# A GPTQ feed-forward on eight cores: the minimum ahead of one-hots, x2's statistics ahead of group two, tables and picks turned elsewhere, words issued behind ctx

## The chip, the cores and the metric

One Trainium2 chip, eight cores. Each core runs the same program on one of the eight batch entries (128 rows of 512 features) and shares no data with the others; the weights are the same on all. The time is the device time of the slowest core, in microseconds.

## The reference

```python
sim = softmax(ctx @ ln(x).T / sqrt(128), axis=0)                        # axis 0: rows of ctx
x = x + tanh(g_xattn) * sim @ ctx
W[k, n] = scales[g_idx[k], n] * (w4[k, n] - (z4[g_idx[k], n] + 1))     # three matrices
h = silu(ln(x) @ Wg) * (ln(x) @ Wu)                                     # 512 -> 1376
out = x + tanh(g_ffn) * h @ Wd                                          # 1376 -> 512
```

Here ln has no weights. The matrices are stored as 4-bit words, eight to an int32, with scales and zero points for groups of 128 rows (4 groups for gate and up, 10 for down). g_idx gives the group of each row and is an input: the kernel looks every row's scales up by it.

## The kernel before, in words

Everything is in SBUF at once, and each engine has its own written order. The engines are tied by semaphores only, so that a wait in one engine's list holds back all that stands behind it in that list.

**Front.** SP (L246 to L253) issues ctx, x, the tables (scales, indices, constants), the first words, the zeros, the words of two more chunks and the down words. VectorE takes the statistics of ctx and x. TensorE transposes both, forms the scores and turns scale tables. VectorE's `one_hots` (L373) turns group indices into 0/1 columns. Its minimum over the scores (L487) gives the bias for Exp on ScalarE (L613). TensorE turns the one-hots (L752), VectorE copies them as `pick_gu` (L489). x2's transpose is built in PSUM from x_neg (L756) and from ctx_neg times probs (L766); ScalarE copies it (`copy_x2T`, L583).

**Weights.** Gate and up have three chunks of columns (352, 512, 512), each with four tiles of 128 rows: 24 tiles, `JOBS`. Eleven down tiles follow, 35 in all, four to a group. For a group, TensorE looks up scales (`gather_group`, L678: a one-hot pick times a turned table, into four PSUM banks). VectorE forms three of the four weights (`weight`, L408: unpacked byte minus 8, times scale). The fourth is GpSimd's (`form`, L270, for tiles 7, 11, ... 31): ScalarE copies its scales (`copy_scales`) and its centred words (`centre_words`) for it. `unpack` (L395) shifts and masks the words. `project(j)` (L698) is the matmul of x2 with tile j, in float32: two passes in the trace for each call. A gather group waits until the weights of the group before it are formed, as their banks are used again.

**Tables.** A table is a bf16 transpose of scale columns split in three parts (`to_turn`; GpSimd places two parts, VectorE the third in `last_parts`, L390). Slots 0 and 1 belong to chunk 0, 2 and 3 to chunk 1, 4 and 5 to chunk 2, slot 6 to down. `turn_tables` (L664) turns them, `copy_table` (L557) and `copy_two_tables` (L561) copy them to SBUF. Zero points go another way: VectorE unpacks them (L421, L423), GpSimd scales and places them (L314 to L329), TensorE turns them (L796), and `zeros_part` (L706) adds their share from the row sums of x2.

**Hidden.** `pool_ln2` is a chain of four small GpSimd instructions (L337 to L344) behind x2's statistics (`bn_stats(2)`); it gives the scale of ScalarE's `gate_tanh` (L590). VectorE's `gate` (L428) and `form_hidden` (L436) follow. TensorE transposes hidden (`turn_hidden`, L713), ScalarE copies it (L595), `down_half` (L719) multiplies by the down weights. Between gather group 5 and project(16), TensorE turns the picks for down (L824), which ScalarE copies (L634), and the down zeros (L829).

What sets the order around the change: the lists as written. GpSimd's list is: scale parts of the tables, zeros, form(0), down zeros, form(1), the pool_ln2 chain, form(2), and the rest. It is not changed. The order of VectorE's middle, as it is before:

```python
            for n in (0, 1, 2, 3):
                weight(n)
            unpack(words[0][:, 1, :], words_loaded[0])
            unpack_zeros()
            for n in (4, 5, 6):
                weight(n)
            dve.wait_ge(valued, 1)
```

## Time and profile before

| | us |
|---|---|
| median of 3 runs (lowest, highest) | 56.45 (56.34, 57.18) |
| the profiled execution | 56.31 |
| its span on the slowest core (core 2) | 54.8 |
| spans of all cores | 54.1 to 54.8 |
| TensorE busy in the span | 47.9 (87%) |
| VectorE, ScalarE, GpSimd busy | 35.6, 21.7, 20.9 |
| transfers, share of 16 DMA engines | 21.4% for the loads, all in the first third |

A span is measured from a core's first to its last instruction; the time of an execution also holds what lies around it. In the rows, PE is TensorE's matmuls, PEld its weight loads, DVE VectorE, ACT ScalarE, POOL GpSimd, SPq the queue of the sync engine. Idle time in square brackets is that just ahead of an instruction, with what ended it.

### The profile page before, as it was taken

How to read it: one execution, taken by the hardware profiler on the slowest of the kernel's cores; microseconds unless marked ns; L12 is line 12 of the kernel's file. 1: busy time of each engine (PE TensorE's matmuls, PEld its weight loads, DVE VectorE, ACT ScalarE, POOL GpSimd, SP SyncE). 2: the span in 40 equal slices, each digit the busy share in tenths (PEclk: the TensorE clock that was granted, in tenths of full speed). 3: DMA queues.
4: the chain of work that ended last, by engine and by line, in shares of the span. 5: the costliest groups of instructions: out<-in, count | busy, mean ns of one | idle time of the engine just before them, and what ended most of it. 6: DMA issues, size and time to landing. Idle time of an engine off the chain costs nothing.

```text
span 54.8 us, 990 instructions; the slowest of 8 cores (54.1 to 54.8 us)
## 1 busy us (share of the span) xinstructions
PE 47.9 (87%) x242; PEld 28.5 (52%) x242; DVE 35.6 (65%) x76; ACT 21.7 (40%) x42; POOL 20.9 (38%) x51
## 2 busy tenths in 40 slices
PE   1998857987999989999959979999999999999900
PEld 1666746674547645242225434236238788888600
DVE  0017677899668599989989999979379391001240
ACT  0904835472424599244293094069540004001000
POOL 3795299900469916268200547006217000000000
PEclk9999999999999999999999999999999999999999
DMA  0489899988200000000000000000000000000024
GB/s 0 109 268 166 247 298 305 305 290 305 84 0 0 18 0 0 0 0 0 0 6 0 0 0 0 0 0 0 0 12 0 0 0 0 0 0 0 0 67 125
DMA packets 1589, 3.57 MB, mean 65 GB/s; under 512 B 176, under 2 KB 816, under 8 KB 1456
## 3 DMA queue, kind: packets, MB, share of 16 engines
q1 hardware_dynamic: 1440, 3.44, 21.4%
q10 hardware_dynamic: 144, 0.07, 0.4%
q8 instruction: 2, 0.03, 0.2%
q14 instruction: 3, 0.02, 0.2%
HBM read 3.25 MB, written 0.26 MB: 64 GB/s over the span
## 4 chain that ended last, share of the span: by engine, by line
PE 63%; DVE 12%; DMA 9%; issue 7%; SPq 1%; DVEq 1%; ACT 1%; ACTq 0%
PE psum L698 30%; PE psum L719 17%; DMA table_words<-tables_in 9%; DVE w L408 4%; PE psum L675 3%; DVE words L395 3%; PE psum L713 3%; PE psum L756 2%; PE psum L671 2%; PE psum L664 2%; PE psum L780 2%; DVE hot_gu L376 1%; DVE hidden L436 1%; PE psum L796 1%; ACT pick_down L634 1%
## 5 line engine op out<-in xcount | busy, mean ns | idle before, releaser
L698 PE MATMUL psum<-w,x2T 128*128 128x512 f32 (+2 forms) x48 | 21.3, 565 | 0.8 <-ACT pick_down L634 0.4
L698 PEld LDWEIGHTS psum<-w,x2T 128*128 128x128 f32 x48 | 8.2, 191 | 7.6 <-issue 6.8
L408 DVE SCALAR_TENSOR_TENSOR w<-words,psum 128x512 f32<-128x512 uint8 (+1 forms) x19 | 10.9, 620 | 1.3 <-PE psum L675 1.2
L719 PE MATMUL psum<-w_down,hiddenT 128*128 128x266 f32 (+1 forms) x40 | 9.5, 386 | 0.0
L719 PEld LDWEIGHTS psum<-w_down,hiddenT 128*128 128x128 f32 x40 | 7.3, 190 | 1.8 <-issue 0.7
L416 DVE SCALAR_TENSOR_TENSOR w_down<-down_words,psum 128x512 f32<-128x512 uint8 (+1 forms) x9 | 5.6, 682 | 2.5 <-PE psum L671 2.5
L270 POOL TENSOR_TENSOR w<-pool_words,pool_scales 128x512 f32<-128x512 bf16 (+1 forms) x5 | 5.7, 1136 | 2.6 <-ACT pool_scales L567 2.6
L567 ACT ACTIVATE pool_scales<-psum 128x512 f32<-128x512 f32 (+1 forms) x7 | 4.0, 573 | 4.1 <-PE psum L675 3.1
L273 POOL TENSOR_TENSOR w_down<-pool_words,pool_scales 128x512 f32<-128x512 bf16 x2 | 2.3, 1164 | 5.5 <-ACT pool_scales L567 5.5
L656 PE MATMUL psum<-const-bfloat16-1.0 128*128 128x256 bf16 x14 | 3.1, 414 | 1.1 <-PEq L101 1.1
L595 ACT ACTIVATE hiddenT<-psum 128x512 f32<-128x512 f32 (+1 forms) x3 | 1.7, 561 | 5.7 <-PE psum L713 5.6
L395 DVE TENSOR_SCALAR words<-words,table_words 128x512 int32<-128x512 int32 (+1 forms) x6 | 3.7, 645 | 0.0
L579 ACT ACTIVATE pool_words<-words 128x512 bf16<-128x512 uint8 (+1 forms) x5 | 3.0, 597 | 1.2 <-DVE words L395 1.2
L354 DVE BATCH_NORM_STATS2 stats<-ctx 128x6 f32<-128x512 f32 x1 | 0.7, 694 | 3.9 <-DMA ctx<-ctx_in 3.9
L561 ACT ACTIVATE table<-psum 128x1024 bf16<-128x1024 bf16 x2 | 2.0, 1023 | 2.4 <-PE psum L664 2.4
L656 PEld LDWEIGHTS psum<-const-bfloat16-1.0 128*128 128x128 bf16 x14 | 1.9, 141 | 1.9 <-issue 1.1
L542 DVE COPY hidden<-psum 128x10 f32<-128x10 f32 x1 | 0.2, 169 | 4.1 <-PE psum L719 4.1
L664 PE MATMUL psum<-ident_b,to_turn 128*128 128x128 bf16 x26 | 2.1, 219 | 0.6 <-DVE to_turn L390 0.6
L664 PEld LDWEIGHTS psum<-ident_b,to_turn 128*128 128x128 bf16 x26 | 1.6, 98 | 1.8 <-issue 1.7
L557 ACT ACTIVATE table<-psum 128x384 bf16<-128x384 bf16 (+1 forms) x3 | 1.6, 518 | 2.2 <-PE psum L664 2.2
L590 ACT ACTIVATE tanh_g<-psum,small 128x512 f32<-128x512 f32 (+1 forms) x3 | 1.9, 638 | 1.2 <-POOL small L344 1.2
L713 PEld LDWEIGHTS psum<-ident,hidden 128*128 128x128 f32 x11 | 1.3, 141 | 2.1 <-issue 2.0
(116 smaller groups left out, 66.1 us busy)
## 6 DMA issues: line engine op xcount, KB each, us to landing
words<-words_in SPq DMA_DIRECT2D x2, 512.0 KB, 7.4
down_words<-down_in SPq DMA_DIRECT2D x1, 1024.0 KB, 10.7
words<-words_in SPq DMA_DIRECT2D x1, 352.0 KB, 6.3
ctx<-ctx_in SPq DMA_DIRECT2D x1, 256.0 KB, 2.8
x<-x_in SPq DMA_DIRECT2D x1, 256.0 KB, 3.6
table_words<-tables_in SPq DMA_DIRECT2D x1, 130.5 KB, 5.1
zq<-zeros_in SPq DMA_DIRECT2D x1, 128.0 KB, 6.2
out<-y SPq DMA_DIRECT2D x1, 128.0 KB, 1.8
```

The lines of the kernel that those rows point to most:

```text
L270: pool.tensor_tensor(w_gu[c][gu][:, t, 0:WIDTH[c]], pool_words[:, k, 0:WIDTH[c]], pool_scales[:, k, 0:WIDTH[c]], ALU.mult).then_inc(pool_f ...
L273: pool.tensor_tensor(down_weight(n - GU_JOBS), split(pool_words[:, k, :]), split(pool_scales[:, k, :]), ALU.mult).then_inc(pool_formed, 1)
L395: dve.tensor_scalar(tile, tile, table_words[:, shift:shift + 1], table_words[:, C_NIBBLES:C_NIBBLES + 1], ALU.logical_shift_right, ALU.bit ...
L408: dve.scalar_tensor_tensor(out=w_gu[c][gu][:, t, 0:WIDTH[c]], in0=byte(words[c][:, gu, :], t), scalar=-CENTRE, in1=gather_bank(n)[:, 0:WID ...
L416: dve.scalar_tensor_tensor(out=down_weight(i, rows), in0=split(byte(down_words[0:rows, slot, :], t)), scalar=-CENTRE, in1=split(gather_ban ...
L567: act.activation(pool_scales[:, k, 0:width], gather_bank(n)[:, 0:width], ACT.Copy).then_inc(pool_scales_copied, 1)
L579: act.activation(pool_words[:, k, 0:width], source, ACT.Copy, bias=-CENTRE).then_inc(pool_words_centred, 1)
L656: pe.matmul(psum[:, 7, 0:2 * P], nc.const_aps.tensor(1.0, [P, P], BF16), nc.const_aps.tensor(1.0, [P, 2 * P], BF16), start=True, stop=True)
L664: mm = pe.transpose(table_ps[slot][:, b * P:(b + 1) * P], to_turn[:, u, :, :].rearrange("p j r -> p (j r)"), ident_b[:, :])
L698: mm = pe.matmul(psum[:, acc_bank[c][gu], 0:width], x2T[:, t, :], w_gu[c][gu][:, t, 0:width], start=(t == 0), stop=(t == KT - 1), skip_gro ...
L713: mm = pe.transpose(turn_ps[c][:, t * P:(t + 1) * P], hidden[:, FIRST_DOWN[c] + t, :], ident[:, :])
L719: return pe.matmul(down_ps[half][:, 0:width], hiddenT[:, i, :] if stationary is None else stationary, w_down[:, i, at:at + width], start=( ...
```

## The change

On SP, the first words are issued only when ctx has landed. All loads behind them are issued later with them.

On VectorE, the minimum over the scores comes ahead of `one_hots`; the pick copy goes to ScalarE, behind Exp. The third part of the long scales is placed behind weights 0 to 3. x2's statistics come behind one unpacking of chunk 1, ahead of weight 8; the second unpacking comes behind weight 10. `gate(0)` and `form_hidden(0)` come ahead of chunk 2's unpackings, one of which goes behind `down_one_hots`.

On ScalarE, tables 2 and 3 are copied together, then table 6 alone, then 4 and 5. `centre_words` and `copy_scales` of tiles 3 and 4 change places with other copies, and the copy of the down picks comes behind both of tile 4's.

On TensorE, the picks' transposes stand between two halves of x_neg's matmuls. Table 2 is turned with table 3, ahead of x2's matmul; table 6 has semaphores of its own. The waits for the one-hot columns of w and for weight 0 come ahead of that for x2T. The sums' transpose and project(6) change places, and so do the zeros' transposes and project(7). The down picks and zeros are turned behind project(17), in bank 1 for the picks, with a wait for gate(1); the copy of the picks is waited for behind project(19).

```diff
@@ -177,9 +177,9 @@
...
         halves = [psum[:, bank].bitcast(BF16).rearrange("p (s n) -> p s n", s=2) for bank in range(6)]
-        table_ps = [halves[4][:, 0], halves[3][:, 0], halves[3][:, 1], halves[1][:, 0], halves[1][:, 1], halves[3][:, 0], halves[3][:, 1]]
+        table_ps = [halves[4][:, 0], halves[3][:, 0], halves[1][:, 0], halves[1][:, 1], halves[3][:, 0], halves[3][:, 1], halves[1][:, 0]]
         pick_gu_ps = halves[5][:, 0, 0:2 * P]
-        pick_down_ps = halves[2][:, 0, 0:3 * P]
+        pick_down_ps = halves[1][:, 0, 0:3 * P]
         zero_table_ps = halves[3]
@@ -246,6 +246,7 @@
...
             sp.dma_start(table_words[:, :], tables_in).then_inc(tables_loaded, 16)
+            sp.wait_ge(ctx_loaded, 16)
             sp.dma_start(words[0][:, :, :], words_in[0]).then_inc(words_loaded[0], 16)
@@ -459,10 +460,6 @@
...
-            def unpack_chunk(c):
-                for gu in range(2):
-                    unpack(words[c][:, gu, :], words_loaded[c])
-
             dve.wait_ge(ctx_loaded, 16)
@@ -480,14 +477,11 @@
...
             group_step(2)
-            one_hots()
...
             dve.tensor_scalar(scored_neg[:, :], score_ps, score_scale, None, ALU.mult, ALU.min, accum_out=exp_bias).then_inc(bias_made, 1)
-            dve.wait_ge(hot_turned, 1)
-            dve.tensor_copy(pick_gu[:, :, :], pick_gu_ps.rearrange("p (m k) -> p m k", m=2)).then_inc(pick_copied, 1)
-            last_parts(long_units, long_cols, scales_placed)
+            one_hots()
             dve.wait_ge(exp_made, 1)
@@ -496,6 +490,7 @@
...
                 weight(n)
+            last_parts(long_units, long_cols, scales_placed)
             unpack(words[0][:, 1, :], words_loaded[0])
@@ -503,23 +498,26 @@
...
             widen_sums()
-            unpack_chunk(1)
+            unpack(words[1][:, 0, :], words_loaded[1])
+            dve.wait_ge(x2_made, 1)
+            bn_stats(2, x2[:, :])
+            bn_aggr(2)
             weight(8)
...
             sum_split(2)
-            bn_stats(2, x2[:, :])
-            bn_aggr(2)
+            unpack(words[1][:, 1, :], words_loaded[1])
             for n in (12, 13, 14):
                 weight(n)
-            unpack_chunk(2)
             gate(0)
             form_hidden(0)
+            unpack(words[2][:, 0, :], words_loaded[2])
             for n in (16, 17, 18):
...
             down_one_hots()
+            unpack(words[2][:, 1, :], words_loaded[2])
             gate(1)
@@ -611,14 +609,17 @@
...
             act.activation(probs[:, :], scored_neg[:, :], ACT.Exp, bias=exp_bias, scale=-1.0, accum_out=exp_sum).then_inc(exp_made, 1)
+            act.wait_ge(hot_turned, 1)
+            act.activation(pick_gu[:, :, :], pick_gu_ps.rearrange("p (m k) -> p m k", m=2), ACT.Copy).then_inc(pick_copied, 1)
             copy_table(1)
-            copy_table(2)
             copy_x2T(0)
...
             centre_words(0)
-            copy_two_tables(3, 1)
-            copy_two_tables(5, 3)
+            copy_two_tables(2, 1)
+            act.wait_ge(down_table_turned, 1)
+            act.activation(table[:, 6, :], table_ps[6], ACT.Copy).then_inc(down_table_copied, 1)
+            copy_two_tables(4, 3)
             centre_words(1)
@@ -626,14 +627,14 @@
...
             gate_tanh(0)
-            centre_words(3)
             copy_scales(3)
             gate_tanh(1)
+            centre_words(3)
             copy_hidden(0)
+            copy_scales(4)
+            centre_words(4)
             act.wait_ge(hot_down_turned, 1)
             act.activation(pick_down[:, :, :], pick_down_ps.rearrange("p (c k) -> p c k", c=3), ACT.Copy).then_inc(pick_down_copied, 1)
-            centre_words(4)
-            copy_scales(4)
             act.wait_ge(down_zeros_turned, 1)
@@ -662,7 +663,7 @@
...
                         mm = pe.transpose(table_ps[slot][:, b * P:(b + 1) * P], to_turn[:, u, :, :].rearrange("p j r -> p (j r)"), ident_b[:, :])
-                mm.then_inc(table_turned, len(slots))
+                mm.then_inc(*((down_table_turned, 1) if slots == (6,) else (table_turned, len(slots))))
@@ -680,7 +681,10 @@
...
                     pe.wait_ge(pool_scales_copied, sum(n < GROUPS * group for n in POOL_TILES))
-                pe.wait_ge(table_copied, min(group, 6) + 1)
+                if group < 6:
+                    pe.wait_ge(table_copied, group + 1)
+                else:
+                    pe.wait_ge(down_table_copied, 1)
                 for n in range(GROUPS * group, min(GROUPS * (group + 1), TILES)):
@@ -693,7 +697,8 @@
...
                 c, gu, t = JOBS[j]
-                wait_formed(j)
+                if j:
+                    wait_formed(j)
                 width = WIDTH[c] + (SUMS if (c, gu) == (0, 0) else 0)
@@ -747,19 +752,17 @@
...
             turn_tables((1,))
-            pe.wait_ge(hot_made, 1)
-            for gu in range(2):
-                mm = pe.transpose(pick_gu_ps[:, gu * P:(gu + 1) * P], hot_gu[:, gu, :, :].rearrange("p t r -> p (t r)"), ident_b[:, :])
-            mm.then_inc(hot_turned, 1)
             pe.wait_ge(x_centred, 1)
...
                           skip_group_check=True)
+                if t == 1:
+                    pe.wait_ge(hot_made, 1)
+                    for gu in range(2):
+                        mm = pe.transpose(pick_gu_ps[:, gu * P:(gu + 1) * P], hot_gu[:, gu, :, :].rearrange("p t r -> p (t r)"), ident_b[:, :])
+                    mm.then_inc(hot_turned, 1)
             pe.wait_ge(pick_copied, 1)
             gather_group(0)
-            pe.wait_ge(table_copied, 2)
-            pe.wait_ge(scales_placed, 3)
-            turn_tables((2,))
             pe.wait_ge(ctx_centred, 1)
@@ -768,34 +771,37 @@
...
+            pe.wait_ge(sum_hot_made, 1)
+            wait_formed(0)
             pe.wait_ge(x2T_copied, 1)
-            pe.wait_ge(sum_hot_made, 1)
             project(0)
...
             project(3).then_inc(summed, 1)
-            pe.wait_ge(table_copied, 3)
+            pe.wait_ge(scales_placed, 3)
+            turn_tables((2, 3))
             pe.matmul(x2_ps, probs[:, :], ctx[:, :], start=True, stop=True).then_inc(valued, 1)
-            turn_tables((3, 4))
             project(4)
             project(5)
+            pe.wait_ge(down_scales_placed, 3)
+            pe.wait_ge(table_copied, 4)
             pe.wait_ge(x2_made, 1)
-            pe.wait_ge(down_scales_placed, 3)
-            turn_tables((5, 6))
+            turn_tables((6,))
+            turn_tables((4, 5))
             gather_group(2)
+            project(6)
             pe.wait_ge(sums_copied, 2)
-            pe.wait_ge(table_copied, 5)
+            pe.wait_ge(down_table_copied, 1)
             pe.transpose(turned_sums_ps, sums_wide[:, :, :, :, :].rearrange("p c m r g -> p (c m r g)"), ident[:, :]).then_inc(sums_turned, 1)
-            project(6)
-            pe.wait_ge(table_copied, 7)
+            project(7)
+            pe.wait_ge(table_copied, 6)
             pe.wait_ge(zeros_placed, 3 * len(COMBO_RUNS))
...
             mm.then_inc(zeros_turned, 1)
-            project(7)
@@ -818,8 +824,10 @@
...
             gather_group(5)
+            project(16)
+            project(17)
             pe.wait_ge(hot_down_made, 1)
-            pe.wait_ge(gated_made, 1)
+            pe.wait_ge(gated_made, 2)
             for c in range(3):
@@ -829,11 +837,9 @@
...
-            pe.wait_ge(pick_down_copied, 1)
-            project(16)
-            project(17)
             project(18)
             project(19)
+            pe.wait_ge(pick_down_copied, 1)
             gather_group(6)
```

## Rows read from the trace of the kernel before

**Rows 1.** Spans and mean granted TensorE clock of the cores.
```profile
core 2: 54.8 us, clock 1.000
...
core 5: 54.4 us, clock 1.000
```

**Rows 2.** The page's chain that ended last, by line, share of the span.
```profile
PE psum L698 30%; PE psum L719 17%; DMA table_words<-tables_in 9%; DVE w L408 4%; PE psum L675 3%; DVE words L395 3%; PE psum L713 3%; PE psum L756 2%; PE psum L671 2%; PE psum L664 2%; PE psum L780 2%; DVE hot_gu L376 1%; DVE hidden L436 1%; PE psum L796 1%; ACT pick_down L634 1%
```

**Rows 3.** The same chain in order of time: start us, us, what.
```profile
1.97 5.07 DMA table_words<-tables_in
...
12.38 0.23 issue
...
16.58 0.45 PE psum L664 x8
```

**Rows 4.** The page's groups: busy us, mean ns | idle before, releaser.
```profile
L698 PE MATMUL psum<-w,x2T 128*128 128x512 f32 (+2 forms) x48 | 21.3, 565 | 0.8 <-ACT pick_down L634 0.4
...
L408 DVE SCALAR_TENSOR_TENSOR w<-words,psum 128x512 f32<-128x512 uint8 (+1 forms) x19 | 10.9, 620 | 1.3 <-PE psum L675 1.2
```

**Rows 5.** Timeline of core 2, front: start us, us, engine, line, operation.
```profile
2.44 0.43 SPq L249 DMA_DIRECT2D words<-words_in  x1
...
3.92 0.69 DVE L354 BATCH_NORM_STATS2 stats<-ctx 128x6 f32<-128x512 f32 x1 [3.92 <-DMA ctx<-ctx_in]
...
7.13 0.29 DVE L476 TENSOR_TENSOR scale_left<-table_words 128x128 f32<-128x128 f32 x1 [0.50 <-DMA table_words<-tables_in]
...
8.31 0.65 DVE L376 TENSOR_TENSOR hot_gu<-index,table_words 128x256 bf16<-128x256 f32 x1
...
9.33 0.40 ACT L613 ACTIVATE probs<-scored_neg,small 128x128 f32<-128x128 f32 x1 [0.15 <-DVE scored_neg L487]
...
10.51 0.43 DVE L495 TENSOR_SCALAR probs<-probs,small,tanhs 128x128 f32<-128x128 f32 x1 [0.18 <-DVE small L492]
...
12.61 1.45 PE L698 MATMUL psum<-w,x2T 128*128 128x360 f32 x4 [0.39 <-DVE w L408]
```

**Rows 6.** The page's DMA issues: KB each, us from issue to landing.
```profile
words<-words_in SPq DMA_DIRECT2D x1, 352.0 KB, 6.3
```

**Rows 7.** Timeline of core 5, front, ScalarE and TensorE.
```profile
8.66 0.49 ACT L557 ACTIVATE table<-psum 128x384 bf16<-128x384 bf16 x1 [1.09 <-PE psum L664]
9.05 0.39 ACT L613 ACTIVATE probs<-scored_neg,small 128x128 f32<-128x128 f32 x1
...
12.05 0.84 PE L698 MATMUL psum<-w,x2T 128*128 128x360 f32 x2 [0.39 <-DVE w L408]
```

**Rows 8.** Timeline of core 2, from the zeros to the transposes of hidden.
```profile
14.35 0.30 POOL L314 TENSOR_SCALAR z_float<-z 128x128 f32<-128x128 int32 x1 [3.33 <-DVE z L423]
...
16.69 0.69 DVE L504 TENSOR_TENSOR x<-psum,x 128x512 f32<-128x512 f32 x1 [0.80 <-PE psum L780]
...
18.24 1.03 POOL L270 TENSOR_TENSOR w<-pool_words,pool_scales 128x352 f32<-128x352 bf16 x1
...
20.09 0.55 PE L796 MATMUL psum<-ident_b,zeros_to_turn 128*128 128x128 bf16 x7 [0.19 <-ACT table L561]
...
23.42 0.19 POOL L337 TENSOR_SCALAR small<-moments 128x1 f32<-128x1 f32 x1 [1.20 <-DVE moments L358]
...
25.30 1.80 DVE L395 TENSOR_SCALAR words<-words,table_words 128x512 int32<-128x512 int32 x2
...
25.34 0.55 ACT L590 ACTIVATE tanh_g<-psum,small 128x352 f32<-128x352 f32 x1 [1.22 <-POOL small L344]
...
26.72 1.13 PE L698 MATMUL psum<-w,x2T 128*128 128x512 f32 x2
...
27.78 0.58 DVE L436 SCALAR_TENSOR_TENSOR hidden<-gated,small,psum 128x352 f32<-128x352 f32 x1 [0.25 <-DVE gated L428]
...
28.51 0.52 PE L713 MATMUL psum<-ident,hidden 128*128 128x128 f32 x3 [0.66 <-DVE hidden L436]
```

**Rows 9.** Timeline of core 2, TensorE at project(16).
```profile
32.19 3.67 PE L698 MATMUL psum<-w,x2T 128*128 128x512 f32 x8 [0.40 <-ACT pick_down L634]
```

4 lines of the change are left out of this document (2 added, 2 removed).

## The prediction

> **What bounds the kernel now.** I read the cores first [rows 1]: core 2 is the slowest with a span of 54.8 us, at full granted clock. The profiled execution took 56.31 us, so 1.5 us lie around the span; the median of the runs shown is 56.45, or 0.14 above it. Then the page's chain of waits [rows 2]: project's matmuls hold 30% of the span and down_half's 17%, both on TensorE, and the transfer of the tables 9%. In order of time [rows 3] the chain shows 5.07 us of that transfer, and 0.23 us of issue just before the first project matmul. Then the groups [rows 4]: 48 passes of project (two to each of the 24 calls) are busy for 21.3 us and idle for only 0.8. From the first project matmul on TensorE is therefore the bound, and each hole in its stream costs its full length. The timeline gives the holes: one before the zero tables' transposes, one before the first transposes of hidden [rows 8], one before project(16) [rows 9]. Idle time as printed is less than the hole, since a pass is drawn to the end of its drain: 0.565 on the mean, while 48 passes cover 21.3 us, which is 0.44 from one to the next [rows 4]. So a stream that could go on goes on 0.1 to 0.2 before the drawn end, and I add that to each idle time. In front of the first project matmul (I call its start P) the bound is a chain of single instructions, and it is not equally long on every core: P is 12.61 on core 2 and 12.05 on core 5 [rows 5, 7].
>
> **Front: the words issued once ctx is there.** On core 2 the tables' transfer runs from 1.97 to 7.04, the first words are issued at 2.44, and VectorE sits idle for 0.50 until the tables are there [rows 3, 5]. On core 5 no such wait is on the way. With the words kept back until ctx is there (VectorE begins on it at 3.92 on core 2 [rows 5]), the tables have only ctx and x ahead of them. I count the 0.50 as won on core 2 and as nothing on core 5. The price: the words are issued 1.5 us later (3.95 for 2.44), and so are all transfers behind them on SP's queue (zeros, two chunks of words, down words). First words: issue to landing was 6.3 us [rows 6], so 10.25 at worst, and 9.5 if the transfer profits from starting closer to its issue. VectorE asks for them right behind probs, which is then at 9.5 + 0.4. At worst 0.35 us of wait on VectorE. The other transfers have more air: chunk one is unpacked behind x2, which starts at 16.69 [rows 8], some 6 us later.
>
> **Front: the minimum ahead of one-hot columns.** The one-hots take 0.65 (8.31 to 8.96), and the score's minimum and Exp stand behind them; Exp starts at 9.33 [rows 5]. Moved behind the minimum, they free at most 0.65. But ScalarE must copy table 0 first: on core 5 this copy starts at 8.66 and Exp follows at 9.05 with no idle time [rows 7]. There nothing is won. On core 2 I take 0.2 (between 0 and 0.65, nearer to core 5's zero). Behind Exp, VectorE had the pick copy and the long scales' third part before the reciprocal. The first now lies on ScalarE and the second behind four weights, so probs, 1.18 us behind Exp on core 2, comes about 0.3 earlier there (0.06 on core 5, whose gap is nearly the bare chain). The cost: the picks' transposes wait for one-hots that end about 0.4 later. TensorE fills that with two of the four x_neg blocks, ScalarE copies the pick right behind Exp, and the first gathers start about 0.3 later. They are needed by the first weight, which waits for the unpacking of the words anyway. The contexts' matmuls queue behind those gathers: between -0.1 and +0.15 against the probs; I take 0.
>
> **Front: waits moved ahead.** Of the waits ahead of project(0), only the one for x2T stays behind the point where x2T comes. The 0.23 of issue [rows 3] is the queue working through what follows. I count 0.2 on every core.
>
> **Front, sum.** Core 2: 0.50 + 0.2 + 0.3 + 0.2 = 1.2, P = 11.4. Core 5: 0.06 + 0.2 = 0.27, P = 11.8. The slowest core is what counts, and it becomes core 5. From 12.61 to 11.8 is 0.8.
>
> **Middle: tables and zeros.** All times now relative to P. Table 2 was turned before P, in TensorE's spare time. Now tables 2 and 3 are turned together behind project(3): 4 blocks more; 8 of them hold TensorE for 0.45 [rows 3], so +0.23. x2's matmul stands behind these 8 blocks, so x2 comes at P + 4.5 instead of P + 4.1 [rows 8]; tables 4 to 6 wait for it and come when project(4) and (5) end, P + 5.4: x2 is made at P + 5.2, no new stall. The hole ahead of the zeros' transposes (TensorE waited for the copy of two tables; 0.19 idle, 0.35 with the drain) goes, since project(7) stands in it: -0.35. But project(7) needs GpSimd's first tile. GpSimd made its zeros and this tile from 14.35 to 19.27, 4.92 us [rows 8]. The zeros' unpacking now has the long scales' third part ahead (+0.45) and starts on VectorE with the same four weights ahead, so z_float starts at P + 2.4 (it was P + 1.74), the tile is done at P + 7.3, and TensorE is there at P + 7.3: +0.1. Net of this part: 0.
>
> **Middle: x2's statistics ahead of group two.** The statistics of x2 are read by a chain on GpSimd that starts at 23.42 = P + 10.8 and ends in the tanh at 25.34, 1.92 us later [rows 8]. In the new order VectorE makes x2 (P + 4.5, 0.6), the sums (0.3), one unpacking (0.5), then bn_stats and bn_aggr (1.0): ready at P + 6.9. The chain does not start at once, however: GpSimd forms its second tile first (an estimate of 1.2, from its first, the last 1.0 of the 4.92 above, with 352 of 512 columns), whose scales and words come from ScalarE behind its table copies (2 and 3 until P + 4.7, 6 until 6.6, 4 and 5 until 7.6, then 0.5 each), at P + 8.7. So the chain starts at P + 9.9 and the tanh at P + 11.9 (it was P + 12.73). On VectorE gate(0) waited behind two unpackings (25.30 to 27.1, 1.8 us); these are moved behind form_hidden and apart. Group 3's weights end at P + 12.7, gate takes 0.5, the wait between 0.25, hidden 0.58: hidden is made at P + 14.1 (it was P + 15.76). TensorE reaches its transposes at P + 14.9. In before project(13)'s two passes start at 26.72 and, at 0.43 each, are through at 27.6; the transposes start at 28.51 (0.66 idle as drawn). That hole goes whole: -0.9. What is late next is nothing within 0.75 us. The first unpacking, 0.5, then stands ahead of weights 16 to 18 (1.9): they end at P + 16.4, and the gathers that need them are due at P + 17.1 (14.9 + 0.4 for the transposes + 4 passes).
>
> **Middle: picks for down.** TensorE turned the picks and the zeros' blocks and then waited for ScalarE's copy. The row of project(16), at 32.19, has 0.40 idle for it, 0.6 with the drain [rows 9]. Now project(16) and (17) stand ahead, (18) and (19) behind (3.4 us in all), and the copy is wanted only by gather group 6. ScalarE has 1.7 us for a copy of 0.5: -0.6. The new wait is for gate(1) (the picks now lie in its bank): VectorE ends it at P + 18.0, TensorE asks at P + 19.2. If this cover were gone, each 0.1 late would cost 0.1. ScalarE's moved copies (scales 3 and 4, words 3 and 4) feed GpSimd tiles that are wanted 1 us and more later: 0.
>
> **Does VectorE keep up?** It is the next engine: 620 ns for each of 19 weights [rows 4]. From P + 14 to P + 25 it has no idle time in my walk. From weight 18 at P + 16.4: down one-hots 0.5, an unpacking 0.5, gate(1) 0.6 (P + 18.0), three weights 1.9, hidden 0.7, four down unpackings 2.25, weights 24 to 26 1.9: P + 24.7. TensorE from P + 17.1: a gather group 0.3, four projects 3.4, picks and zeros' blocks 0.7, gathers and zeros' part 0.6, project(20) 0.9, transposes 0.5, two projects 1.7: P + 25.2. 0.5 to spare. After that everything is paced by TensorE alone, as before.
>
> **Sum.** Middle: 0 - 0.9 - 0.6 = -1.5 on every core. Core 5: 54.4 - 0.27 - 1.5 = 52.6; core 2: 54.8 - 1.2 - 1.5 = 52.1. The slowest span falls from 54.8 to 52.6, the execution from 56.31 to 54.1, and 0.1 more against the median: **54.2 us**.
>
> **Rivals.**
> A. The holding back does not bring the tables earlier. For it: the tables were issued ahead of the words. Against it: the words follow by only 0.47, and core 5 has the same issues and no wait. Then core 2 keeps its 0.50 wait, P = 11.9, and is again the slowest: 54.8 - 0.7 - 1.5 = 52.6. The sum is the same within 0.1; with Exp's 0.2 and probs' 0.3 lost as well, P is 12.4 and the time 54.7 us. The Trainium skill (DMA: Bandwidth & Descriptors, Queues, rings and completion order) says that each DMA engine takes the descriptors of a ring in their order; by that, words issued behind the tables cannot go ahead of them, and this rival holds. No run so far shows single rings.
> B. The middle gives back half: GpSimd's first tile, or the second and with it the chain behind x2's statistics, or VectorE without slack comes up to 0.8 late. All of them hang on the first words: with a landing of 10.8 on a late core (a later ctx, 6.3 behind it), weights and zeros shift by up to 0.9. Gain 2.2 - 0.9 = 1.3, and 0.4 less at a VectorE point: 55.5 us, within 2%.
> C. Slower: the first words land late. On the slowest core a landing up to 10.3 is free; beyond it the first weights, the zeros' unpacking and GpSimd's first tile all move, and project(7) with them, one for one. The gain of 2.2 is eaten at 12.5; a landing at 13.9 costs 1.4: 57.8 us. For it: 1.5 us later issue, and a full DMA queue behind. Against it: they were issued ahead of the large transfers and still are.
>
> **How the numbers follow.** Forecast (53.4 to 54.9) 0.63; A's worse form 0.14 (54.7); B 0.19 (55.5); C 0.04 (57.8). About 2% (1.13 us) is what a measurement of this kernel tells from no change. Faster by over 2% (under 55.3): forecast and A, and a quarter of B, 0.82. Same 0.14, slower 0.04. The range goes down by 0.8 (Exp's 0.65 in full, and no wait for project(7)) and up to B: 53.4 to 55.6.
>
> **What would show it.** Right: no wait on the tables' transfer over 0.1 us on any core; P under 12 on the slowest; no idle time before the transposes of hidden, and none before project(16); TensorE without holes over 0.2 us from P on; the time from P to the end shorter by 1.5 us. Wrong: VectorE idle on the words' transfer; project(7) waiting for GpSimd by more than 0.3; TensorE waiting for weight 18 or 26; P unchanged on most cores and at 12.6 on the slowest; or a granted clock under full in the front, where a new hole lies between x_neg's blocks.

## The result, and the profile after

The changed kernel takes 54.48 us (median of 4 runs, 54.35 to 55.92) against 56.81 for the kernel before beside it (56.34 to 57.63). The ratio is 0.961, with a 95% interval of 0.948 to 0.973. The longest execution of each kernel was over 1.5% above its shortest, and the ratio leaves these two out; without them the medians are 54.46 and 56.45. The profiled execution took 54.46 us with a slowest span of 52.9. The forecast was 54.2 us and a span of 52.6.

The cores [rows 1 of before: 54.8 on core 2]:

```profile
core 1: 52.9 us, clock 1.000
...
core 5: 52.4 us, clock 1.000
...
core 7: 52.9 us, clock 0.998
```

All eight lie between 52.4 and 52.9; before, between 54.1 and 54.8. From the page, the chain by line, two groups (busy us, mean ns | idle before) and two DMA issues (us to landing) [rows 2, 4, 6]:

```profile
PE psum L703 38%; PE psum L724 18%; DMA ctx<-ctx_in 6%; PE psum L676 4%; PE psum L665 3%; DVE stats L355 3%; PE psum L718 2%; PE psum L757 2%; PE psum L672 2%; PE psum L785 2%; PE psum L711 1%; PE psum L769 1%; PE psum L837 1%; ACT x2T L581 1%; PE psum L803 1%
...
L703 PE MATMUL psum<-w,x2T 128*128 128x512 f32 (+2 forms) x48 | 21.6, 567 | 0.2 <-ACT x2T L581 0.2
...
L409 DVE SCALAR_TENSOR_TENSOR w<-words,psum 128x512 f32<-128x512 uint8 (+1 forms) x19 | 10.9, 622 | 1.2 <-PE psum L676 0.7
...
words<-words_in SPq DMA_DIRECT2D x1, 352.0 KB, 4.1
...
table_words<-tables_in SPq DMA_DIRECT2D x1, 130.5 KB, 3.1
```

The tables' transfer has left the chain (9% before), project's share is 38% for 30%, and the idle time ahead of its 48 passes is 0.2 us for 0.8. The first words land 4.1 us behind their issue instead of 6.3: at 8.4, for 8.7 before, though issued 1.85 us later. Over all cores they land at 7.2 to 8.9, before at 7.9 to 9.1. The tables take 3.1 us instead of 5.1. Each figure is that of the slowest core of its execution.

Timeline of core 1, front [rows 5, 7]:

```profile
4.29 0.33 SPq L250 DMA_DIRECT2D words<-words_in  x1
4.31 0.69 DVE L355 BATCH_NORM_STATS2 stats<-ctx 128x6 f32<-128x512 f32 x1 [4.31 <-DMA ctx<-ctx_in]
...
6.57 0.28 DVE L473 TENSOR_TENSOR scale_left<-table_words 128x128 f32<-128x128 f32 x1
...
7.89 0.35 DVE L483 TENSOR_SCALAR_CACHE_REDUCE scored_neg<-psum,small 128x128 f32<-128x128 f32 x1 [0.26 <-PE psum L749]
...
8.17 0.71 DVE L377 TENSOR_TENSOR hot_gu<-index,table_words 128x256 bf16<-128x256 f32 x1
...
8.38 0.49 ACT L555 ACTIVATE table<-psum 128x384 bf16<-128x384 bf16 x1 [1.04 <-PE psum L665]
...
8.76 0.39 ACT L611 ACTIVATE probs<-scored_neg,small 128x128 f32<-128x128 f32 x1
...
9.40 0.38 ACT L613 ACTIVATE pick_gu<-psum 128x256 bf16<-128x256 bf16 x1
...
9.69 0.35 DVE L489 TENSOR_SCALAR probs<-probs,small,tanhs 128x128 f32<-128x128 f32 x1 [0.18 <-DVE small L486]
...
10.03 0.33 PE L676 MATMUL psum<-table,pick_gu 32*128 32x352 bf16 x4 [0.23 <-ACT pick_gu L613]
...
11.63 1.45 PE L703 MATMUL psum<-w,x2T 128*128 128x360 f32 x4 [0.18 <-ACT x2T L581]
```

No wait for the tables stands ahead of scale_left. Exp follows ScalarE's copy of table 0 with no idle time. The first project matmul, P, is at 11.63; over the eight cores P is 11.2 to 11.64, where before it was 11.75 to 12.61. The middle of core 1 [rows 8], and then TensorE at project(16) [rows 9]:

```profile
13.79 0.30 POOL L315 TENSOR_SCALAR z_float<-z 128x128 f32<-128x128 int32 x1 [2.91 <-DVE z L424]
...
16.21 0.69 DVE L499 TENSOR_TENSOR x<-psum,x 128x512 f32<-128x512 f32 x1 [0.88 <-PE psum L785]
...
17.64 0.85 POOL L271 TENSOR_TENSOR w<-pool_words,pool_scales 128x352 f32<-128x352 bf16 x1
...
19.61 0.55 PE L803 MATMUL psum<-ident_b,zeros_to_turn 128*128 128x128 bf16 x7
...
20.95 0.69 DVE L454 SCALAR_TENSOR_TENSOR sum_left<-sum_left,table_words 128x128 f32<-128x128 bf16 x1
...
21.58 0.19 POOL L338 TENSOR_SCALAR small<-moments 128x1 f32<-128x1 f32 x1
...
22.21 0.40 PE L676 MATMUL psum<-table,pick_gu 32*128 32x512 bf16 x4 [0.27 <-issue]
...
23.85 0.55 ACT L588 ACTIVATE tanh_g<-psum,small 128x352 f32<-128x352 f32 x1 [0.47 <-POOL small L345]
...
25.33 0.58 DVE L437 SCALAR_TENSOR_TENSOR hidden<-gated,small,psum 128x352 f32<-128x352 f32 x1 [0.25 <-DVE gated L429]
...
26.96 0.49 PE L718 MATMUL psum<-ident,hidden 128*128 128x128 f32 x3
```

```profile
29.43 1.98 PE L703 MATMUL psum<-w,x2T 128*128 128x512 f32 x4
```

The hole ahead of the zeros' transposes (19.61), that ahead of the transposes of hidden (26.96) and that ahead of project(16) (29.43) are gone. There is a new one: gather group 3, at 22.21, with 0.27 idle as drawn. It begins at P + 10.58, where P is the start of the first project matmul; in before it began at P + 10.32 with no idle time.

| distance, us | before, core 2 | changed, core 1 |
|---|---|---|
| P | 12.61 | 11.63 |
| P to the transposes of hidden | 15.90 | 15.33 |
| the transposes of hidden to the end of down_half | 23.57 | 23.01 |
| the end of down_half to the end of the span | 2.69 | 2.95 |

The last line holds the stores; on the other cores of before it was 2.7 to 3.0, so core 2 was at the short end.

Held against the forecast, P on the slowest core is 11.64 and not 11.8. From P to the end of the span the cores need 41.2 us on the mean, for 42.35 before: 1.15 us less, where the forecast had 1.5.

### The profile page after: what moved, and what is told of

Read it like the earlier page. It is cut to its first block, busy times and chain, and to the rows that moved or that the text cites. A ratio compares the mean times of both kernels' runs of the same rounds, so it can differ in the third digit from the quotient of the medians.

```text
span 52.9 us, 991 instructions; the slowest of 8 cores (52.4 to 52.9 us)
## 1 busy us (share of the span) xinstructions
PE 47.6 (90%) x242; PEld 28.9 (55%) x242; DVE 33.9 (64%) x75; ACT 21.8 (41%) x43; POOL 20.8 (39%) x51
## 4 chain that ended last, share of the span: by engine, by line
PE 76%; DMA 6%; DVE 5%; issue 4%; POOL 1%; ACT 1%; DVEq 1%; ACTq 0%; POOLq 0%
PE psum L703 38%; PE psum L724 18%; DMA ctx<-ctx_in 6%; PE psum L676 4%; PE psum L665 3%; DVE stats L355 3%; PE psum L718 2%; PE psum L757 2%; PE psum L672 2%; PE psum L785 2%; PE psum L711 1%; PE psum L769 1%; PE psum L837 1%; ACT x2T L581 1%; PE psum L803 1%
## 5 line engine op out<-in xcount | busy, mean ns | idle before, releaser
L396 DVE TENSOR_SCALAR words<-words,table_words 128x512 int32<-128x512 int32 (+1 forms) x6 | 3.1, 513 | 0.0
L676 PE MATMUL psum<-table,pick_gu 32*128 32x512 bf16 (+1 forms) x24 | 2.2, 361 | 0.5 <-issue 0.3
L676 PEld LDWEIGHTS psum<-table,pick_gu 32*128 32x128 bf16 x24 | 0.7, 91 | 3.6 <-issue 3.5
L437 DVE SCALAR_TENSOR_TENSOR hidden<-gated,small,psum 128x512 f32<-128x512 f32 (+1 forms) x3 | 2.1, 689 | 0.3 <-DVE gated L429 0.3
## 6 DMA issues: line engine op xcount, KB each, us to landing
table_words<-tables_in SPq DMA_DIRECT2D x1, 130.5 KB, 3.1
```

Source lines behind the costliest of these rows:

```text
L396: dve.tensor_scalar(tile, tile, table_words[:, shift:shift + 1], table_words[:, C_NIBBLES:C_NIBBLES + 1], ALU.logical_shift_right, ALU.bit ...
L676: pe.matmul(gather_bank(n)[:, 0:WIDTH[c]], pick_gu[rows, gu, :], table[rows, 2 * c + gu, 0:WIDTH[c]], start=True, stop=True, tile_position ...
```

## The experiments

"Time" is the median, and "ratio" is that to the kernel before, which ran beside each group of experiments at 56.6 to 56.8 us; "P to hidden" is the distance from the first project matmul to the transposes of hidden, 15.32 or 15.33 on every core of the changed kernel. Most ratios are known to within 0.01, or 0.5 us. Smaller effects rest on distances in the traces, and each run has one profiled execution.

**1. The hold taken away.**

```diff
-            sp.wait_ge(ctx_loaded, 16)
             sp.dma_start(words[0][:, :, :], words_in[0]).then_inc(words_loaded[0], 16)
```

> The changed kernel with one wait less: SP issues the first words without waiting for ctx, as before the change. Theory (the hold shortens the tables' transfer where the words would share it): on some cores the tables need 4 to 5 us from issue to landing instead of 3.0 to 3.9, on the slowest of these VectorE waits up to 0.5 us for them again, and the slowest core's first project matmul comes at about 12.0 instead of 11.64; span 53.2 instead of 52.9, time +0.3 to +0.5 us. Rival (ring order, the words never stood in the tables' way): landing of the tables unchanged, no wait, time equal within 0.1 us. Either way the first words land earlier than in the changed kernel (issue at 2.4 instead of 4.3).

55.07 us, ratio to before 0.967 (0.957 to 0.977), 0.6 above the changed kernel. The tables land 3.8 to 5.8 us behind their issue on the eight cores; in the profiled execution of the changed kernel it is 3.0 to 3.9. On core 6, from its DMA issues and its timeline:

```profile
table_words<-tables_in SPq DMA_DIRECT2D x1, 130.5 KB, 5.8
```

```profile
7.86 0.29 DVE L472 TENSOR_TENSOR scale_left<-table_words 128x128 f32<-128x128 f32 x1 [1.10 <-DMA table_words<-tables_in]
```

VectorE waits 1.10 us there, P is at 12.53 and the core is the slowest, 53.6 us.

One pair of executions overstates this. Twelve profiled executions have the hold or, in experiment 3, a longer one: that of the changed kernel and those of experiments 2 to 9. On their 96 cores the tables take 2.9 to 5.1 us, 3.7 on the mean, and the timelines draw a wait for them on 11 cores. On the 16 cores without the hold they take 3.4 to 5.8 us, 4.35 on the mean, with a wait on 5. So the hold makes the late tables rarer and does not end them. An example is core 7 of the second kernel of experiment 5, whose front is that of the changed kernel:

```profile
6.96 0.29 DVE L473 TENSOR_TENSOR scale_left<-table_words 128x128 f32<-128x128 f32 x1 [0.86 <-DMA table_words<-tables_in]
```

That wait cost little: P is at 11.62 there, 4.66 behind scale_left, where it is 5.06 on most cores whose tables were in time. The words do, on the mean, lengthen transfers that were issued ahead of them, x too: it needs 3.5 and 3.6 us on the mean of the eight cores without the hold, and 3.2 to 3.4 in each of the twelve executions with it.

**2. The hold alone, on the kernel before.**

The edit is the line that experiment 1 takes out, put into the kernel before.

> The kernel before with the hold alone added: the first words wait for ctx. Theory (the hold is worth what the tables' lateness costs the slowest core): the tables land 3.0 to 3.9 us behind their issue, no core waits 0.1 us for them, the slowest core's first project matmul comes at 12.0 to 12.1 instead of 12.61, time 0.4 to 0.6 us below the kernel before, ratio about 0.99. Rival (the later words take back what the tables win): ratio 1.00 or over.

55.93 us, ratio 0.992 (0.988 to 0.996): about 0.4 us, between 0.2 and 0.7. The tables need 3.0 to 4.1 us with no wait on any core. P is 12.05 on the slowest core for 12.61, 11.49 on the best for 11.75, and 11.75 for 12.03 on the mean. So the hold gains most on the worst core, and some 0.3 us on the others as well.

**3. Words later still.**

```diff
-            sp.wait_ge(ctx_loaded, 16)
+            sp.wait_ge(scored, 1)
```

> The changed kernel with the first words, and all loads behind them, issued only once the scores are there (about 7.6 instead of 4.3). Theory (rival C of the prediction: a landing up to 10.3 is free, beyond it everything moves one for one): with the 3.5 to 4.6 us from issue to landing of the changed kernel the words land at 11.3 to 12.0, VectorE waits for them by 1.4 to 2.0, the first project matmul comes at 12.6 to 13.1, and the time is 55.5 to 56.2. Rival (TensorE catches up, since its later waits have slack): under 55.2.

55.85 us, ratio 0.988 (0.983 to 0.993). The loads go out 2.8 to 3.9 us later, core for core, and the words land 2.9 to 3.5 us behind their issue. On core 3:

```profile
11.59 0.46 DVE L396 TENSOR_SCALAR words<-words,table_words 128x352 int32<-128x352 int32 x1 [1.70 <-DMA words<-words_in]
...
12.94 0.84 PE L703 MATMUL psum<-w,x2T 128*128 128x360 f32 x2 [1.49 <-DVE w L409]
```

VectorE waits 1.70 us for the words and TensorE 1.49 for weight 0. On the cores where the unpacking began at 10.25 to 10.4, P was 11.6 to 11.7; with 11.35 it was 12.69, with 11.59 it was 12.94: P is the start of the unpacking plus 1.35. If the unpacking is early, P is instead 0.53 behind the start of x2T's copy. The two are equal where the unpacking starts 0.82 ahead of that copy: at 10.3 on the slowest core, whose copy starts at 11.1, and at 9.8 on core 4, whose copy starts at 10.61. From P on the distances are those of the changed kernel within 0.03. So the price curve of rival C holds for the slowest core, free part and slope, and the landing in the changed kernel's profile (8.4) was 1.9 us inside the free part.

**4. Statistics and gate both back.**

```diff
             unpack(words[1][:, 0, :], words_loaded[1])
-            dve.wait_ge(x2_made, 1)
-            bn_stats(2, x2[:, :])
-            bn_aggr(2)
             weight(8)
...
             sum_split(2)
+            dve.wait_ge(x2_made, 1)
+            bn_stats(2, x2[:, :])
+            bn_aggr(2)
...
+            unpack(words[2][:, 0, :], words_loaded[2])
+            unpack(words[2][:, 1, :], words_loaded[2])
             gate(0)
             form_hidden(0)
-            unpack(words[2][:, 0, :], words_loaded[2])
...
-            unpack(words[2][:, 1, :], words_loaded[2])
             gate(1)
```

> The changed kernel with x2's statistics behind sum_split(2) and gate(0), form_hidden(0) behind both unpackings of chunk 2, both as before the change. Theory (the hole ahead of the transposes of hidden was made by these two): TensorE idles 0.7 us and more there, and the distance from the first project matmul to the transposes of hidden grows from 15.3 to about 16.2; span +0.9 us, time about 55.4. Rival (the hole went for another reason, such as project(7) and the tables): less than 0.3 us of idle time, time under 54.8.

55.62 us, ratio 0.979 (0.971 to 0.986). P to hidden is 16.30 to 16.33, 1.0 longer. Core 3:

```profile
25.27 1.63 DVE L396 TENSOR_SCALAR words<-words,table_words 128x512 int32<-128x512 int32 x2
...
26.83 0.51 DVE L429 SCALAR_TENSOR_TENSOR gated<-tanh_g,psum 128x352 f32<-128x352 f32 x1
...
28.31 0.52 PE L718 MATMUL psum<-ident,hidden 128*128 128x128 f32 x3 [0.82 <-DVE hidden L437]
```

TensorE idles 0.82 as drawn ahead of the transposes, and the gate starts right behind the two unpackings, with no wait for the tanh.

**5. Each of the two alone.**

The first kernel has the statistics' half of experiment 4's edit, the second the half of the gate and the unpackings.

> The changed kernel with x2's statistics alone moved back behind sum_split(2). With gate(0) moved back too, the distance from the first project matmul to the transposes of hidden was 16.32 against 15.33, and the gate had no idle time ahead of it (VectorE's own unpackings were what it stood behind). Theory of the prediction (the chain behind the statistics carries the hole): hidden comes 0.8 us later, the transposes of hidden wait 0.5 us and more, time about 55.1. Rival (the statistics alone are worth nothing, because GpSimd forms its second tile before it looks at them and the gate has 0.75 us to spare): distance 15.3 to 15.5, time 54.4 to 54.7.

> The changed kernel with gate(0) and form_hidden(0) alone moved back behind both unpackings of chunk 2. Theory (VectorE's order carries the hole): hidden is made 1.0 to 1.5 us later, of which up to 0.85 was to spare, so the distance from the first project matmul to the transposes of hidden is 15.7 to 16.3; time 54.9 to 55.5. Rival (only both together make the hole, each alone stays under its slack): distance under 15.5, time under 54.7.

Statistics alone back: 55.33 us, ratio 0.980 (0.971 to 0.988). Core 0:

```profile
25.91 0.52 DVE L429 SCALAR_TENSOR_TENSOR gated<-tanh_g,psum 128x352 f32<-128x352 f32 x1 [0.79 <-ACT tanh_g L588]
...
27.41 0.52 PE L718 MATMUL psum<-ident,hidden 128*128 128x128 f32 x3
...
30.07 0.40 PE L676 MATMUL psum<-table,pick_gu 32*128 32x512 bf16 x4 [0.42 <-DVE w L409]
```

The gate waits 0.79 for the tanh. P to hidden is only 0.3 longer (15.63 to 15.65), with no idle time drawn ahead of the transposes, where my theory had 0.5 and more. But a second hole opens behind it: gather group 5, at 30.07, waits for weight 18, since hidden, one unpacking and three weights moved back as one. Both places together cost 0.8 us, so the theory's time came out and its place did not. Gate alone back: 54.61 us, ratio 0.967 (0.959 to 0.975), P to hidden 15.33 or 15.34, no hole. So my rival for the statistics and my theory for the gate both fell. The early statistics carry 0.8 of the 1.0 us that both are worth from P on. The gate's place ahead of the unpackings is worth nothing as long as they are early, and the last 0.2 if they are late.

**6. The picks for down back.**

```diff
-            project(16)
-            project(17)
             pe.wait_ge(hot_down_made, 1)
-            pe.wait_ge(gated_made, 2)
+            pe.wait_ge(gated_made, 1)
...
+            pe.wait_ge(pick_down_copied, 1)
+            project(16)
+            project(17)
             project(18)
             project(19)
-            pe.wait_ge(pick_down_copied, 1)
```

With it the picks go back to bank 2, and ScalarE copies them ahead of the scales and words of tile 4.

> The changed kernel with the picks and zeros for down turned ahead of project(16) again, in their old bank, with the wait for the picks' copy ahead of project(16) and the copy ahead of ScalarE's scales and words of the fourth GpSimd tile. Theory: 0.4 us of idle time as drawn (0.6 of hole) ahead of project(16) comes back, all later TensorE work 0.5 to 0.6 us later; time about 55.0. Rival (the wait is hidden, or the gathers behind are bound by VectorE anyway): time within 0.15 us of the changed kernel.

55.14 us, ratio 0.972 (0.965 to 0.978), 0.6 to 0.7 above the changed kernel. Core 4, TensorE at project(16):

```profile
30.85 1.53 PE L703 MATMUL psum<-w,x2T 128*128 128x512 f32 x3 [0.40 <-DVE w L409]
```

The 0.40 of idle time is back. The releaser named in the row is a weight of a later group, for which project(16) does not wait. The copy of the picks ends at 30.60, 0.25 ahead of the matmul, as it did in before (31.94 and 32.19). From the transposes of hidden to the last matmul it is 23.54 us, for 23.01.

**7. The one-hots ahead of the minimum again.**

```diff
             group_step(2)
+            one_hots()
...
-            one_hots()
             dve.wait_ge(exp_made, 1)
```

> The changed kernel with the one-hots ahead of the minimum over the scores again. Theory of the prediction (the minimum ahead is worth 0 to 0.2, because Exp waits for ScalarE's copy of table 0): Exp 0 to 0.2 later, first project matmul 0 to 0.2 later relative to VectorE's last step on the indices. Rival (the move costs: the picks' transposes come 0.3 earlier now, and with them the gathers that stood 0.1 ahead of ctx_neg's matmuls): first project matmul 0.05 to 0.1 earlier, time 54.3 to 54.5. Against both: with Exp later by 0.3 on all cores, time 54.8.

54.56 us, ratio 0.967 (0.959 to 0.975). From scale_left to P it is 5.05 to 5.07 on seven of the cores. In the changed kernel it is 5.06 or 5.07 on six and 4.93 or 4.94 on two. So the minimum ahead costs nothing there and gains 0.13 at most: Exp is bound by table 0. The eighth, core 6, is the one whose tables came late, by 0.18 us:

```profile
7.58 0.77 DVE L377 TENSOR_TENSOR hot_gu<-index,table_words 128x256 bf16<-128x256 f32 x1
...
8.72 0.40 ACT L611 ACTIVATE probs<-scored_neg,small 128x128 f32<-128x128 f32 x1 [0.27 <-DVE scored_neg L484]
```

Its one-hots take 0.77, Exp waits 0.27 for the minimum behind them, and starts 2.33 behind scale_left; P is 5.20 behind it. With the minimum ahead, Exp starts 1.95 to 1.98 behind scale_left on such cores (core 3 of the unaltered kernel in experiment 9, core 5 of experiment 6, core 7 of experiment 4), and P is 4.67 to 5.08 behind it. So on a core with late tables the move does bring Exp forward, by some 0.35 us. One core is all that shows it.

**8. TensorE's waits ahead of project(0) in their old order.**

```diff
+            pe.wait_ge(x2T_copied, 1)
             pe.wait_ge(sum_hot_made, 1)
             wait_formed(0)
-            pe.wait_ge(x2T_copied, 1)
```

> The changed kernel with the waits for the one-hot columns and for weight 0 behind the one for x2T again, as before the change. Theory: TensorE's queue takes about 0.1 for each, so the first project matmul comes 0.74 behind the start of x2T's copy instead of 0.53; time about 54.7. Rival (queue work is hidden): 0.53 unchanged.

55.48 us, ratio 0.980 (0.974 to 0.987): 0.9 to 1.0 above the changed kernel, and more than the theory or its rival allows. The 0.21 is there: P comes 0.74 behind the start of x2T's copy on every core, for 0.53. The rest lies elsewhere, and not on all cores. P to hidden is 15.3 on cores 0 and 7 and 16.2 on cores 1 to 6. In two more executions, which have no trace, four of the eight spans are 53.4 to 54.0 and four are 52.4 to 52.9. Core 4, and then core 0, of the same execution:

```profile
17.02 1.27 DVE L396 TENSOR_SCALAR words<-words,table_words 128x512 int32<-128x512 int32 x1
...
17.15 0.86 POOL L271 TENSOR_TENSOR w<-pool_words,pool_scales 128x352 f32<-128x352 bf16 x1
...
23.01 0.40 PE L676 MATMUL psum<-table,pick_gu 32*128 32x512 bf16 x4 [0.75 <-DVE sum_left L454]
```

```profile
17.19 0.54 DVE L396 TENSOR_SCALAR words<-words,table_words 128x512 int32<-128x512 int32 x1
...
17.74 0.85 POOL L271 TENSOR_TENSOR w<-pool_words,pool_scales 128x352 f32<-128x352 bf16 x1
...
22.32 0.40 PE L676 MATMUL psum<-table,pick_gu 32*128 32x512 bf16 x4 [0.27 <-issue]
```

The same unpacking takes 1.27 us on core 4 and 0.54 on core 0. On core 4 GpSimd's first tile starts 0.13 behind it and runs its full 0.86; on core 0 the tile starts 0.55 behind. The other cores fall in with these two: 1.25 to 1.27 on all of cores 1 to 6, and 0.54 on core 7. GpSimd's zeros hang on VectorE and not on P, so with P 0.2 later GpSimd comes 0.2 earlier against VectorE's work on x2: z_float starts at P + 1.95 on cores 1 to 6 and at P + 2.10 on cores 0 and 7. In the eleven other profiles of the changed kernel and its variants it never starts before P + 2.15, and on none of their 88 cores does the unpacking take over 0.65. The time lost reaches TensorE: gather group 3 starts at P + 11.44 on core 4 and at P + 10.59 on core 0. The Trainium skill (SBUF — State Buffer, Who interferes with whom) says that a tensor_scalar in a two-port mode and a GpSimd instruction take a shared pair of ports whole, one after the other, and that issue order decides who blocks. The unpacking's 1.27 against 0.54 agrees with one of the two blocking. Who held the ports when is not in a row: by the start times VectorE was first (17.02 and 17.15), and yet its instruction is the long one. That the phase is the cause rests on which cores are long in these profiles; no run moves GpSimd alone.

The kernel before has both orders too, and there it costs nothing. Core 0, and then core 2, of its profiled execution:

```profile
16.78 1.84 DVE L395 TENSOR_SCALAR words<-words,table_words 128x512 int32<-128x512 int32 x2
...
18.54 0.67 DVE L408 SCALAR_TENSOR_TENSOR w<-words,psum 128x512 f32<-128x512 uint8 x1
```

```profile
17.56 1.00 DVE L395 TENSOR_SCALAR words<-words,table_words 128x512 int32<-128x512 int32 x2
...
19.21 0.69 DVE L408 SCALAR_TENSOR_TENSOR w<-words,psum 128x512 f32<-128x512 uint8 x1 [0.65 <-PE psum L675]
```

The pair of unpackings takes 1.84 us on five of its cores and 1.00 on three, and P to hidden is 15.87 to 15.90 on all. VectorE had 0.65 us of idle time ahead of weight 8, which took the loss up. With the statistics there instead, this cover is gone.

**9. The new hole taken out.**

```diff
-            pe.wait_ge(sums_split, 3)
-            pe.wait_ge(zeros_copied, 1)
             gather_group(3)
+            pe.wait_ge(sums_split, 3)
+            pe.wait_ge(zeros_copied, 1)
```

> The changed kernel with the two waits that only the zeros' part needs (third split of the sums, copy of the zeros' table) moved from ahead of gather group 3 to behind it. Theory (these two are what keeps group 3: the split ends at 21.64, five waits follow it in TensorE's queue at about 0.1 each, and the gathers start at 22.21 with 0.27 idle): the gathers start some 0.35 us earlier behind project(9), without idle time, and everything behind comes 0.3 to 0.4 us earlier; time about 54.1. Rival (the gathers wait for weight 10 itself, which ends at 21.03, or TensorE's queue is slow in any order): start unchanged within 0.1, time unchanged.

> The changed kernel unaltered, so that the others of this call can be held against it on the same chip: time 54.3 to 54.6 by all theories, distance from the first project matmul to the end 41.1 to 41.3.

> The kernel of e6_zero_waits_behind again, beside the unaltered changed kernel on the same chip. Theory (the two early waits held the gathers of group 3 by 0.35 us, and nothing later gives it back): 0.3 to 0.5 us faster than the changed kernel, distance from the first project matmul to the end about 40.7. Rival: within 0.1 us of it in time.

The second of these runs is the changed kernel unaltered, the third is the altered one again.

First time: 54.27 us, ratio 0.955 (0.947 to 0.962). Again, beside the unaltered changed kernel: 54.22, ratio 0.958 (0.950 to 0.965), for 54.55 and 0.963 (0.957 to 0.970). P to hidden is 15.0 on all cores both times. Core 4 of the repeat:

```profile
21.01 0.69 DVE L454 SCALAR_TENSOR_TENSOR sum_left<-sum_left,table_words 128x128 f32<-128x128 bf16 x1
...
21.93 0.40 PE L676 MATMUL psum<-table,pick_gu 32*128 32x512 bf16 x4
```

The third split still ends at 21.70, but the gathers now start at 21.93 with no idle time. On all 16 cores of the two profiles they start at P + 10.24 or 10.25. Two comparisons give 0.2 and 0.3 us in time and the traces give 0.34; the intervals of the ratios overlap, so it is the distance that shows the gain. This version is the fastest that ran.

## Why the prediction came out right, and where it missed

The time fell inside the range and 0.3 us above the forecast. One step missed, the first of the middle, by 0.34 us. A slowest P that was 0.16 under the forecast hid part of that.

**Front, the hold.** Right in mechanism and about right in size. The 0.50 of core 2 went, and experiments 1 and 2 give the hold 0.4 to 0.6 us. But the forecast had it as a gain of core 2 alone and as nothing on core 5; experiment 2 moves P by 0.28 us on the mean of the cores. And "no wait on the tables' transfer over 0.1 us on any core", a sign of being right, held in the profiled execution by luck: seven of the twelve profiles with the hold have such a wait. The landing was better than my bounds: I forecast 9.5 to 10.25, and it came at 8.4. I had taken the long 6.3 us as what a transfer of words needs, though about half of it went when they were issued late enough (2.9 to 3.5 us in experiment 3). Rival A (no earlier tables) fell: it held that words behind the tables cannot slow them. The Trainium skill (DMA: Bandwidth & Descriptors, Queues, rings and completion order) says that a DMA engine takes the descriptors of a ring in order, and also that a later one may finish its write before an earlier one. I had drawn from the first that the tables' time could not grow. The runs show that it does: 4.35 us on the mean without the hold, 3.7 with it.

**Front, the minimum and Exp.** The argument that table 0 binds Exp was right for cores whose tables are in time, core 5 among them. For core 2, whose tables were late, I gave the move 0.2. Experiment 7 has one core of that kind, and there it is of that order (Exp 0.35 later without the move). Where the tables are in time the new order also costs a little: from scale_left to x2T's copy it is 4.46 us in before and 4.53 or 4.54 on six cores of the changed kernel (4.40 on two). The 0.06 for probs on core 5 did not come.

**Front, the sum.** P on the slowest core was to be 11.8 and was 11.64, and that is partly the draw of one execution. The chain from scale_left to P became 0.14 shorter on these six (5.20 and 5.06), where the forecast had 0.27 for core 5. The rest is that scale_left starts at 6.15 to 6.59, before at 6.55 to 6.85 where nothing waited for the tables. In the six profiles of experiments 4 to 8 the slowest P is 11.7 to 12.1.

**Front, the waits.** 0.2 predicted, 0.21 measured in experiment 8. What I did not see is that this step also sets the phase between VectorE and GpSimd 5.5 us later, worth 0.9 us more on six of the eight cores of that profile. That the changed kernel stays clear of it is luck: nothing in the prediction asked for it.

**Middle, tables and zeros: "net of this part: 0".** This is the step that missed, by 0.34 us. The hole ahead of the zeros' transposes went as forecast, and project(7) did not wait for GpSimd, whose tile was done at P + 6.9 and not at P + 7.3. Without the new hole TensorE comes to gather group 3 at P + 10.24 (experiment 9) for P + 10.32 in before, so the terms that I did add up were right within 0.1; no run undoes the tables' new order by itself. But the prediction does not look at gather group 3. TensorE waits there for the third split of the sums on VectorE, and four more waits stand behind that one in its queue, at 0.1 each by experiment 8. Core 2 of before:

```profile
21.47 0.90 DVE L453 SCALAR_TENSOR_TENSOR sum_left<-sum_left,table_words 128x128 f32<-128x128 bf16 x1
...
22.93 0.40 PE L675 MATMUL psum<-table,pick_gu 32*128 32x512 bf16 x4
```

The split was done at 22.37, P + 9.8, and the gathers began 0.56 behind it, with no idle time, as project(9) streamed just long enough to cover the waits. In the changed kernel x2 and the statistics stand ahead of the split, which ends at P + 10.0, and the gathers start 0.57 behind it again, at P + 10.58. TensorE would have been there 0.34 earlier. Experiment 9 moves two of the waits and gets this back.

**Middle, statistics.** I forecast 0.9 for the hole ahead of hidden. From gather group 3 to the transposes of hidden it is 5.57 us in before and 4.75 in the changed kernel, a gain of 0.82. The walk behind it was close: the chain on GpSimd starts at P + 9.95 for P + 9.9, and hidden is made at P + 14.3 for P + 14.1. Of the 0.82, 0.26 is lost again because gather group 3 starts later, and 0.57 is left in P to hidden. Experiment 5 shows that the statistics carry it. It also shows a mistake in reading: I took VectorE's two unpackings ahead of the gate for half the story, and with early statistics they have cover (TensorE stands at project(10) to (13) then).

**Middle, picks.** 0.6 predicted. From the transposes of hidden to the last matmul the changed kernel needs 0.56 less, and undoing it costs 0.53 there and 0.6 in time.

**VectorE keeps up.** Right: no wait for weight 18 or 26 in the changed kernel. Weight 18 has so little to spare that in experiment 5 a delay of 0.8 opened a hole there too.

**Rivals B and C.** The middle gave back 0.34 and not the 0.9 of B, and from another place. C's curve was measured in experiment 3. In the changed kernel's profile the landing is far from its bound, but not in every execution: in that of experiment 6 the words land at 10.0 to 10.4 on cores 1, 3 and 7, and P comes 0.6 behind the start of x2T's copy there instead of 0.53.

## What to carry to other kernels

When waits on TensorE's queue stand in a row, the instruction behind them starts one step per wait after the last event, about 0.1 us each in experiment 8, so put ahead of it only the waits that it needs. A transfer that a whole chain hangs on can be worth a gap behind it in the issue order (0.4 us here), as long as the held-back load still lands ahead of its first use; measure that slack once by delaying it on purpose. Landings vary (7.2 to 8.9 us in one execution here, up to 10.4 in another), so read them from several executions. A move of 0.2 us can flip which of two engines comes first at a place neither of them seems to share: compare all cores of one execution, since the lucky and the unlucky order can both be in it. Idle time of an engine off the critical path can be what hides such a loss.

## What the runs showed of the hardware that was not expected

- An unpacking (tensor_scalar on 128x512 int32) took 0.54 us on two cores and 1.25 to 1.27 us on six of one execution; GpSimd's product started 0.55 behind it on the two and 0.11 to 0.13 on the six.
- The same 130.5 KB of tables needed 2.9 to 5.1 us from issue to landing (3.7 on the mean of 96 cores) with nothing issued behind them for 2 us or more, and 3.4 to 5.8 (4.35 on the mean of 16) with 2.5 MB issued behind them from 0.5 us on.
- The first words landed no later although they were issued later: at 7.2 to 8.9 (issue at 3.7 to 4.3) for 7.9 to 9.1 (issue at 2.4); issued at 7.1 to 8.0, they took only 2.9 to 3.5 us.
